# Output products on other steps of the attention, and half of the shared expert computed in the token phase

### What is the reference?

```python
x = x + attention(layernorm(x))          # 16 heads, latent keys and values, rope, causal softmax

def ffn(x):                              # called on layernorm(x), and added to x
    h = rmsnorm(x, norm_w)
    scores = softmax(h @ router_w.T)     # 32 experts
    topk_w, topk_ids = top_k(scores, 4)
    topk_w = topk_w / sum(topk_w)
    routed = sum over k of topk_w[k] * expert[topk_ids[k]](h)     # 512 -> 256 -> 512 each
    shared = (silu(h @ sg) * (h @ su)) @ sd                       # 512 -> 512 -> 512
    return x + routed + shared
```

### What was edited?

In the attention, three output products move to other steps. They leave steps 14, 15 and 19 for 13, 14 and 20. Before, those of steps 15 and 19 shared a step with a product of values (19 is step 3 of the next round, and products of values lie on steps 3, 5, ... 17); now only the one on step 13 does. VectorE adds a product that shares its step in that same step (`added_at_once`), the others in the step after (`added_after`). VectorE's sum of squares moves ahead of the scaling of the projection.

The shared expert of the odd groups moves to the token phase. There TensorE computes block `f` = 0 of a group between its router and its ranks, blocks 1 and 2 after the ranks, and block 3 and the down products within the next group; each result goes through ScalarE into memory (`sd_dram`). Gate and up have one accumulator there (in the last phase two), and so has down. The low part of the shared weights is now made by GpSimd in two pieces at the start of that phase, by VectorE in eight before. In the last phase only the even groups are computed, and the odd ones are loaded and added; results are stored by SyncE's queue instead of ScalarE's. Loops over groups in both phases are unrolled, and several semaphores are merged.

```diff
-    OUT_AT = {8: 0, 10: 1, 12: 2, 14: 3, 15: 4, 16: 5, 18: 6, 19: 7}
+    OUT_AT = {8: 0, 10: 1, 12: 2, 13: 3, 14: 4, 16: 5, 18: 6, 20: 7}
...
+    def added_at_once(kind, u):
+
+        return outputs_at(kind, u) if values_at(kind, u) else []
+
+    def added_after(kind, u):
+
+        return outputs_at(kind, u - 1) if u > 0 and not values_at(kind, u - 1) else []
...
                 for u in range(steps_in(kind)):
-                    for d, t, place in outputs_before(kind, u):
...
+                    for d, t in added_after(kind, u):
+                        add_output(d, t)
...
                             nc.vector.bn_aggr(mean_var[:, e, :], stats[:, e, :]).then_inc(ln_aggr, 1)
+                    for d, t in added_at_once(kind, u):
+                        add_output(d, t)
+                    for i in projections(kind, u - 1) if u > 0 else []:
+                        n = TB * (r + 1) + i
+                        dve.wait_ge(squared, n + 1)
+                        nc.vector.tensor_reduce(sums[:, i, :], squares[:], AXIS_X, ALU.add).then_inc(summed, 1)
```

The token phase, GpSimd, ScalarE, VectorE and TensorE in this order:

```diff
+            def split_shared():
...
+                for half in range(2):
+                    part = slice(half * HALF, (half + 1) * HALF)
+                    nc.gpsimd.tensor_tensor(flat(keep.shared_lo[:])[:, part], w_raw[:, part],
+                                            flat(keep.shared_hi[:])[:, part], ALU.subtract).then_inc(shared_low, 1)
...
+                if g + 1 < G:
+                    square(g + 1)
+                if shares:
+                    for f in range(1, SF - 1):
+                        silu_of(g, f)
+                        inner_high(g, f)
+                if downs:
+                    for t in range(GT):
+                        stage_down(g - 1, t)
...
-                shared_low(g)
                 choose(g, column + 1)
+                if shares:
+                    shared_inner(g, 0)
+                if downs:
+                    shared_inner(g - 1, SF - 1)
                 weights_and_ranks(g)
+                if shares:
+                    shared_inner(g, 1)
                 if ahead >= 1:
                     rmsnorm(g + 1)
+                if shares:
+                    shared_inner(g, 2)
+                if ahead >= 1:
                     for t in range(GT):
                         turned_low(g + 1, t)
...
+            def shared_gate_up(g, f):
+                pe.wait_ge(shared_low, 2)
+                pe.wait_ge(inner_done, SF * (g // 2) + f)
+                cols = slice(f * P, (f + 1) * P)
+                for w in range(2):
+                    for c in range(DC):
+                        mm3(nc.tensor, gate_up[:, w, :],
+                            (keep.shared_hi[:, w, c, cols], keep.shared_lo[:, w, c, cols]),
+                            (hT_hi[:, 1, c, :], hT_lo[:, 1, c, :]), start=c == 0, stop=c == DC - 1,
+                            signal=gu_filled if c == DC - 1 and w == 1 else None)
+
+            def shared_down(g, t):
+                pe.wait_ge(inner_lo_done, SF * (g // 2) + SF)
+                pe.wait_ge(staged, GT * (g // 2) + t)
+                cols = slice(t * P, (t + 1) * P)
+                for f in range(SF):
+                    mm3(nc.tensor, down_ps[:], (inner_hi[:, f, cols], inner_lo[:, f, cols]),
+                        (keep.shared_hi[:, 2, f, :], keep.shared_lo[:, 2, f, :]), start=f == 0, stop=f == SF - 1,
+                        signal=down_filled if f == SF - 1 else None)
+
+            for g in range(G):
+                shares, downs = g % 2 == 1, g % 2 == 0 and g >= 2
                 for t in range(GT):
                     turn_h(g, t)
                 router(g)
                 turn_logits(g)
+                if shares:
+                    shared_gate_up(g, 0)
+                if downs:
+                    shared_gate_up(g - 1, SF - 1)
                 ranks(g)
...
+                if shares:
+                    for f in range(1, SF - 1):
+                        shared_gate_up(g, f)
+                if downs:
+                    for t in range(GT):
+                        shared_down(g - 1, t)
+            shared_gate_up(G - 1, SF - 1)
+            for t in range(GT):
+                shared_down(G - 1, t)
```

The last phase, VectorE and TensorE (`j` counts the even groups, HALF is 4):

```diff
+            for j in range(HALF):
                 for f in range(SF):
...
                     nc.vector.tensor_tensor(inner_lo[:, f, :], inner[:, f % 2, :], inner_hi[:, f, :],
                                             ALU.subtract).then_inc(inner_lo_done, 1)
+                    if j > 0:
+                        add_rows(2 * j - 1, f)
                 for t in range(GT):
...
+                    add_shared(2 * j, t)
+                for t in range(GT):
+                    if j + 1 < HALF:
+                        turned_low(j + 1, t)
+                    add_rows(2 * j, t)
+                for t in range(GT):
+                    add_shared(2 * j + 1, t)
...
+            for j in range(HALF):
+                for t in range(GT):
+                    turn_h(j, t)
+                pe.wait_ge(turn_lo, j * GT + GT)
                 for f in range(SF):
...
+                    gate_and_up(j, f)
                 for t in range(GT):
...
+                    down(j, t)
```

More of the change, by code:

```diff
@@ L1053, in _, with square @@
             nc.scalar.activation(router_hi[:], router_raw[:], ACT.Copy).then_inc(w_hi_done, 1)
[L1054 to L1057, removed]
+            def square(g):
                 for t in range(GT):
@@ L1070, in _ @@
                 nc.scalar.activation(logits[:], small[:, :, 0:E], ACT.Copy).then_inc(logits_copied, 1)
+                if shares:
+                    silu_of(g, 0)
+                if downs:
+                    silu_of(g - 1, SF - 1)
                 act.wait_ge(less_done, g + 1)
                 nc.scalar.activation(top_exp[:], top_less[:], ACT.Exp).then_inc(exp_done, 1)
+                if shares:
+                    inner_high(g, 0)
+                if downs:
+                    inner_high(g - 1, SF - 1)
+                if g + 1 < G:
[7 more added lines that the diff above has]
+                        stage_down(g - 1, t)
+            silu_of(G - 1, SF - 1)
+            inner_high(G - 1, SF - 1)
+            for t in range(GT):
+                stage_down(G - 1, t)
+            for b in range(2):
+                act.wait_ge(stage_stored[b], 16 * GT * G // 4)
         @block.vector
@@ L1202, in _ @@
                 turned_low(0, t)
[L1203 to L1209, removed]
+            for g in range(G):
+                group(g, g % 2, g // 2, 3 + 4 * (g % 6), min(2, G - 1 - g))
+            shared_inner(G - 1, SF - 1)
         @block.tensor
@@ L1245, in ranks @@
                 last.then_inc(rank_filled, 1)
-            def group(g):
+            def shared_gate_up(g, f):
[16 more added lines that the diff above has]
+                        signal=down_filled if f == SF - 1 else None)
+            for g in range(G):
+                shares, downs = g % 2 == 1, g % 2 == 0 and g >= 2
                 for t in range(GT):
@@ L1251, in group @@
                 turn_logits(g)
+                if shares:
+                    shared_gate_up(g, 0)
+                if downs:
+                    shared_gate_up(g - 1, SF - 1)
                 ranks(g)
-            with pe.Fori(0, G) as g:
-                group(g)
+                if shares:
+                    for f in range(1, SF - 1):
+                        shared_gate_up(g, f)
+                if downs:
+                    for t in range(GT):
[3 more added lines that the diff above has]
+                shared_down(G - 1, t)
 def experts(nc, keep, table_dram, h_dram, w12, y_dram):
@@ L1679, in shared_and_combine, with by_tile, load_h, load_sd @@
         block = ctx.enter_context(nc.Block())
+        def by_tile(a, g):
+            return a[g:g + 1].rearrange("o (t p) d -> p (o t) d", p=P)
         @block.sync
         def _(sp):
-            def load_h(g, s):
-                sp.dma_start(h[:, s], h_dram[bass.ds(g, 1)].rearrange("o (t p) d -> p (o t) d", p=P)) \
-                  .then_inc(h_loaded[s], 16)
-            def load_bases(g, b):
-                sp.dma_start(total[:, b], base_dram[bass.ds(g, 1)].rearrange("o (t p) d -> p (o t) d", p=P)) \
-                  .then_inc(base_loaded[b], 16)
-            for g in range(2):
-                load_h(g, g)
-                load_bases(g, g)
-            with sp.Fori(1, G // 2) as i:
-                for b in range(2):
-                    g = 2 * i + b
-                    sp.wait_ge(turn_filled, (g - 1) * GT)
-                    load_h(g, b)
-                    sp.wait_ge(stored[b], 16 * GT * i)
-                    load_bases(g, b)
+            def load_h(j):
+                sp.wait_ge(turn_filled, GT * j)
+                sp.dma_start(h[:], by_tile(h_dram, 2 * j)).then_inc(h_loaded, 16)
+            def load_sd(j):
+                if j > 0:
+                    sp.wait_ge(down_added, 2 * GT * j)
```

(126 more changed lines are left out.)

238 lines of the change are left out of this document (128 added, 110 removed).

### Where does the old version spend its time?

One profiled execution on the slowest core, in us unless ns is written; L12 is line 12 of the kernel. 1 busy time (PEld: TensorE's weight loads), 2 busy tenths in 40 slices (PEclk: granted clock), 3 DMA queues, 4 the chain that ended last, 5 costly groups with the idle time before them and its releaser, 6 DMA issues. The chain is left out here.

```text
span 4130.0 us, 71752 instructions
## 1 busy us (share of the span) xinstructions
PE 3454.0 (84%) x21254; PEld 2971.4 (72%) x21255; DVE 2672.9 (65%) x5924; ACT 1723.4 (42%) x3893; POOL 1499.8 (36%) x2695
## 2 busy tenths in 40 slices
PE   2698998888989889889889889833279999999998
PEld 1587887777878778778778778722167777777777
DVE  3676777777777777778777767766334444445566
ACT  3454554555555445445445445421133333332111
POOL 1322222222222222222223222126556556651554
PEclk8899999999999999999999999965589999999999
DMA  7200000211101110110120010059254454542665
GB/s 293 83 30 31 34 25 36 85 35 37 35 25 37 65 55 24 37 35 24 39 77 34 24 37 34 11 171 97 36 185 168 162 199 165 185 152 87 206 203 161
DMA packets 119830, 357.25 MB, mean 87 GB/s; under 512 B 16960, under 2 KB 17344, under 8 KB 114272
## 3 DMA queue, kind: packets, MB, share of 16 engines
q1 hardware_dynamic: 60064, 208.42, 16.6%
q0 software_dynamic: 31808, 94.60, 7.2%
q10 hardware_dynamic: 27648, 50.34, 3.2%
HBM read 258.34 MB, written 94.96 MB: 86 GB/s over the span
## 5 line engine op out<-in xcount | busy, mean ns | idle before, releaser
L593 ACT ACTIVATE at_probs<-at_slot,at_shift 128x128 f32<-128x128 f32 (+7 forms) x512 | 381.3, 745 | 618.6 <-DVE at_shift L664 616.9
L43 PE MATMUL at_sum_ps<-at_pT_hi,at_lat_hi 128*128 128x256 f32 (+1 forms) x1280 | 372.0, 291 | 118.3 <-DVE at_acc L641 118.3
L606 DVE TENSOR_TENSOR at_pT_lo<-at_turn,at_pT_hi 128x512 fp32r<-128x512 f32 (+3 forms) x768 | 402.5, 550 | 88.8 <-ACT at_pT_hi L536 83.9
L739 PE MATMUL at_turn<-at_ident,at_probs 128*128 128x128 f32 x2304 | 367.2, 282 | 62.0 <-DVE at_probs L631 25.6
L512 POOL TENSOR_TENSOR at_sums_eps<-at_sums,at_att_eps 128x4 f32<-128x4 f32 x256 | 53.5, 209 | 972.9 <-DVE at_sums L706 972.9
L521 POOL TENSOR_TENSOR at_turned<-at_qk,at_cos 128x128 f32<-128x128 f32 x256 | 119.1, 465 | 771.2 <-DVE at_qk L681 771.2
L606 DVE TENSOR_TENSOR at_oT_lo<-at_sum_ps,at_oT_hi 128x256 fp32r<-128x256 f32 x256 | 108.6, 424 | 447.9 <-ACT at_oT_hi L536 447.9
L664 DVE TENSOR_REDUCE at_shift<-at_slot 128x1 f32<-128x128 f32 (+7 forms) x512 | 384.1, 750 | 0.3 <-PE at_slot L764 0.3
L44 PE MATMUL at_sum_ps<-at_pT_lo,at_lat_hi 128*128 128x256 f32 (+1 forms) x1280 | 381.7, 298 | 0.0
L536 ACT ACTIVATE at_pT_hi<-at_turn 128x512 fp32r<-128x512 f32 (+3 forms) x768 | 349.7, 489 | 72.0 <-PE at_turn L739 63.2
L45 PE MATMUL at_sum_ps<-at_pT_hi,at_lat_lo 128*128 128x256 f32 (+1 forms) x1280 | 379.6, 297 | 0.0
(11 more groups left out here) (269 smaller groups left out, 10384.5 us busy)
## 6 DMA issues: line engine op xcount, KB each, us to landing
ex_w_raw<-in_w SPq DMA_DIRECT2D x32, 1536.0 KB, 7.9
scratch_y<-ex_y ACTq DMA_DIRECT2D x160, 256.0 KB
at_wqk_hi<-scratch_w_hi SPq DMA_DIRECT2D x32, 640.0 KB, 3.9
at_wqk_lo<-scratch_w_lo SPq DMA_DIRECT2D x32, 640.0 KB, 5.1
at_wvo_hi<-scratch_w_hi SPq DMA_DIRECT2D x32, 512.0 KB, 3.6
at_wvo_lo<-scratch_w_lo SPq DMA_DIRECT2D x32, 512.0 KB, 4.5
pw_raw<-in_attn_w SPq DMA_DIRECT2D x8, 1280.0 KB, 7.9
at_x_in<-in_x SPq DMA_DIRECT2D x17, 512.0 KB, 3.6
```

The source lines that it names most:

```text
L43: pe.matmul(out, a, b, start=start, stop=False)
L593: nc.scalar.activation(probs[:, s % 2, 0:width], slot[:, s % 2, 0:width], ACT.Exp, bias=shift[:, s % 2:s % 2 + 1], accum_out=row_sum[:, s ...
L606: return nc.vector.tensor_tensor(dst, src, high, ALU.subtract).then_inc(signal, 1)
L739: last = nc.tensor.transpose(turn[:, w % 2, k - blocks[0], :], probs[:, s % 2, k * P:(k + 1) * P], ident[:])
```

### What were the times without the change?

| | before |
|---|---|
| median of 3 runs | 4138.6 us (4124.33 to 4140.3) |
| profiled execution, its own time | 4131.58 us |
| span of the profiled execution | 4130.0 us |
| TensorE matmul busy | 3454.0 us (84%) |
| VectorE busy | 2672.9 us (65%) |
| ScalarE busy | 1723.4 us (42%) |
| GpSimd busy | 1499.8 us (36%) |
| mean granted TensorE clock | 0.936 |

### What was expected?

The prediction took TensorE to set the attention's pace, with its largest wait for VectorE's addition of output products. Attention minus 105, last phase minus 65 and token phase plus 60 us gave 4030 us, range 3955 to 4105.

### Faster or slower?

The edit saved 2.7% of the run time.

The kernel takes 4019.36 us (4017.78 to 4029.77, four runs) against 4132.15 us for the kernel before in the same runs: a ratio of 0.9732, with a 95% interval of 0.9703 to 0.9761.

The account below looks back on a forecast made before the run.

Parts of the forecast that it names:

- two terms for the shared expert: Token phase and last phase: the moved matmuls cost plus 60 us in the first and give minus 65 us in the second.
- the attention's term: Attention: new steps and sums added at once shorten TensorE's 153.1 us wait for VectorE's addition of output products, minus 105 us.
- The division: Attention: about two thirds of the 153 us come off, the rest shows up in other waits, such as 65.2 us on rope.
- said plus 60 us: Token phase: at 0.2 to 0.4 us a matmul, about 8 to 18 us of each group lie on the chain.
- said minus 65 us: Last phase: loses half of the shared expert and takes 250 us instead of about 315.
- the step that failed: Last phase: of 126 us of matmuls not all comes back, because of gathers, weighted additions and waits for turned rows; 250 us.
- The other side: Slower case: clock stays low in both phases, token phase grows 130 us, last gains 25, attention 70; 4174 us; slower 0.09.

### Why was the prediction right, and where its terms were off?

**The main cause.** The kernel is 113 us faster (4132 to 4019 us) because TensorE hardly waits any more in the attention for VectorE to add an output product's sum: that wait fell from 153.1 to 9.4 us. With the attention's part alone the kernel took 4049 us against 4152 us on the same chip, 103 us less; with the move of the shared expert alone it took 4150 us, no difference. The prediction said 4030 us. Part of that closeness is luck: its two terms for the shared expert were wrong by 24 us (token phase) and 22 us (last phase) in opposite directions, and the attention's term came out near for a reason that it did not have.

**The attention: said minus 105 us, measured minus 98 us between the two traces, and minus 108 us between two kernels on one chip.** The step said that a product of values stands behind an addition that VectorE reaches only in its next step, that two thirds of 153 us of waits go, and that the rest shows up in other waits, such as the one for rope. The mechanism held. What the step did not name is why the wait was long: one of the two shared steps is the last of a round, and behind it VectorE had the rest of its step and, in every second round, a turn of its loop; the wait was 5.16 us there, 2.94 us where no loop turned, and about 1.1 us on the other shared step.

The division did not hold. Up to the last addition 144.5 us of this wait went (153.9 to 9.4), and 92 us, nearly two thirds of it and not one third, came back: 56.6 us for the low part of the keys (13.4 to 70.0) and 35.8 us at "issue" (6.6 to 42.4), none for rope (65.2 to 64.4). The time still fell by 98 us, because TensorE's wait for probabilities fell by 20 us and its busy time by 25 us, for which the step had no term. The "issue" is TensorE at the turn of its own loop, 3.7 us in the two rounds shown and 12 times in all, as often as this loop turns; in the kernel before it showed 0.9 us there, behind the 5.16 us. The wait for the keys comes with the change's own third edit: VectorE's sum of squares (0.68 us) now stands ahead of the low part of the keys, where it stood behind it (in the trace before, 1048.19 us for the keys and 1048.58 us for the sum). In the trace after, for example, the sum of squares starts at 1038.61 us, the low part of the keys ends at 1040.00 us, and TensorE goes on at 1040.06 us after 0.74 us of waiting for it. All three runs with only the attention changed have that edit, and 63 to 70 us of this wait. No run leaves it out, so what it costs or gives by itself is not shown.

**New steps or adding at once.** The prediction gave credit to both without dividing it. With the new steps but every sum added a step later the kernel lost 83 us; with the old steps but the sums added at once, 75 us; with both, 103 us. Each takes away most of the same wait, so their gains do not add up (83 + 75 is 158). That the sum of step 13 has to be added at once was not needed to be rid of the wait: with every sum added a step later TensorE waited 13.8 us for sums in the whole attention, against 9.0 us with the sum added at once. The attention still ended 14 us later in the trace: about 5 us are this wait and 8 us TensorE's busy time (2250.3 and 2258.5 us). They are spread over the rounds, 0.4 us each on average; why the busy time differs stays open.

**The token phase: said plus 60 us, measured plus 36 us (plus 37 us between two kernels on one chip).** The step put the moved matmuls on the chain from one group's ranks to the next group's turns, and took the growth of that chain for the growth of the phase. For the chain it was about right: from the first group's indices to the last group's the time grew by 53 us (181.3 to 234.5). But the phase does not end with the chain; GpSimd's scatters of the table follow. Before the change they ran on for another 50 us behind the last index (2940.8 to 2991.0 us), and after it for 25 us (2899.7 to 2924.3), so that 20 us of the growth vanished between the last index and the experts. Most of this is idle time that GpSimd spends before its 114th of 128 scatters, of before and then of after:

```profile
2973.31 0.95 POOL L1026 DMA_INDIRECT scratch_table<-ft_token,ft_entry_u  x1 [20.34 <-issue]
```

```profile
2906.40 0.95 POOL L1042 DMA_INDIRECT scratch_table<-ft_token,ft_entry_u  x1 [5.25 <-issue]
```

The profile names nothing that it waits for, so why it shrank stays open. Up to the first group's indices the phase took 52.1 us before and 55.4 us after, so GpSimd's split of the weights at its start (13.9 us of its time) delayed the first group by 3.3 us at most, and TensorE shows no wait for it. With three quarters of the shared matmuls left out, the chain was 203.7 us; with all of them it was 234.5, 251.1 and 256.3 us in three traces. By these traces, which are from several chips, 31 to 53 us go with the matmuls. TensorE also waits 33.5 us in the trace after for the moved half's own intermediate results; how the two share the 53 us is not shown.

**The last phase: said minus 65 us, measured minus 43 us (minus 41 us on one chip).** Eight of the 22 us are a misread start: the phase before was taken as 315 us, from 3815 us on, and lasted 307.4 us (its first load was issued at 3821.9 us). The other 14 us are the new length, put at 250 us and measured as 264.3: the step that failed looked for the new bound in the gathers, the additions and TensorE's waits for turned rows, and not in the order of the loads. After the change two loads of a group's input stood in SyncE's queue behind the stores of the group ahead, and each put 16 us on the chain. With these loads asked for before those stores, the phase fell from 264.3 to 244.3 us. What is left is led by GpSimd's gathers, 43% of the chain of waits: 139 us of instructions and 34 us between them, and a wait of 29.8 us for VectorE to free the rows. With three quarters of the remaining matmuls left out, and the loads still late, the phase still took 239.0 us. So of an estimated 126 us of matmuls taken from this phase (four groups of 144 at the 0.218 us of the trace before), 43 us came off the time. The two late loads held back 20 us more; these two runs suggest that most of the remainder was not to be had from TensorE.

**The other side.** The way to a slower kernel was a clock that stays low in both phases. In the token phase it rose instead, from 0.56 to 0.89 and 0.96 in its middle, as TensorE became busy for 31 of 40 us. The Trainium skill, page "TensorE: Matmul & The Clock Gate", Part 1, says that the idle clock is 1.2 GHz and that activity releases the full 2.4 GHz; the trace agrees, with 0.56 where TensorE was busy for 11 of 40 us and 0.96 where it was busy for 31. In the last phase the clock did fall, from 1.00 (3840 to 3960 us before) to between 0.66 and 0.97 in stretches of 40 us (3780 to 3980 us after), lowest where TensorE waited for a late load and was busy for 17.6 of 40 us.

**Left open.** The token phase of one and the same code lasted 290, 308, 307 and 313 us in four traces (the kernel before and three with only the attention changed), and 326, 346 and 353 us in three with the moved half. The 308, 307, 313 and 346 us are from one chip, the others from other executions, at least in part on other chips. Part of the difference is GpSimd's idle time before the 114th scatter: 20.3, 30.4, 27.3 and 33.3 us in the first four, and 5.3, 4.2 and 5.7 us in the last three. The rest lies in the chain of groups; why either differs stays open. The last phase does not differ like this (307.4 and 307.6 us before, 264.3 and 266.6 us after the change).

### What carries over to other kernels?

Where two products share an accumulator, look at what the engine that empties it still has to do first: the price of a shared step is that queue. Here it was highest where the loop turned, 5.16 us against 1.1 us inside a round. A wait that goes may come back elsewhere: here nearly two thirds of it did, so count all waits of the engine and its busy time before and after. Work moved into an idle engine is worth what the phase that loses it can do without it; find that phase's second bound (here, with the loads in time, 244 us of 307, led by GpSimd's gathers) before counting the moved matmuls as a gain. After a bound has been taken away, look at the order of each queue again: a load that nobody waited for was two times 16 us on the chain once TensorE had become quick enough to need it.

### What did the runs show of the hardware?

A wait can cost more than its length. After the 5.16 us at the end of a round the granted clock was 0.60 for 5 us, most of it at the lower of the two levels; the second row is a stretch of 5 us a little later.

```profile
1031.00:1036.00 5.00, 4.80 (x24) 4.68 (x24) 0.00 (x0) 0.14 (x1) 0.00 (x0) 0.60 0.02 3
1041.00:1046.00 5.00, 5.00 (x45) 4.95 (x44) 2.06 (x8) 1.65 (x6) 1.51 (x4) 1.00 0.02 5
```

A matmul of the same shape (128x256) shows as 0.41 us in the first and 0.28 us in the second. After the 2.94 us wait of the other round the granted clock stayed at 1.00. In the kernel after, the 3.7 us at the loop's turn have the effect of the 5.16 us: the granted clock was 0.66 in the next 5 us (25 matmuls) and 1.00 in the 5 us behind them (46), so most of this loss has stayed.

The shared expert's silu between the router's exponentials makes ScalarE change its tables in the token phase, where it changed none before:

```profile
L1092 ACT ACT_TABLE_LOAD x8 | 10.3, 1283 | 0.1
...
L1127 ACT ACT_TABLE_LOAD x7 | 9.0, 1283 | 0.1
```

These are 19.3 us of ScalarE; how much of them lies on the chain is not shown. The Trainium skill, page "ScalarE: Activation LUTs", "What ACT_TABLE_LOAD costs", gives about 1283 ns for one load, and the trace agrees.
